# Zero fills in 96 partitions, rounding on ScalarE, best logits found earlier, expert weights loaded together, and a joining stage in steps of two tiles

## The chip, the cores and the metric

The kernel runs on one core of a Trainium2 chip. The metric is device time in microseconds of one execution of the whole program.

## What is computed

Two layers over 8192 tokens of width 256. `_L0_attn_ref`, `_L1_attn_ref` and the two `_ffn_ref` are an attention with phases, a two-way state scan, and two mixtures of experts (8 experts with top 2, 32 experts with top 1).

```python
    x = L0_attn_x
    xn = _layernorm(x, axis=-1)
    x = x + _L0_attn_ref(xn, ...) + _L0_ffn_ref(xn, ...)
    xn = _layernorm(x, axis=-1)
    x = x + _L1_attn_ref(xn, ...) + _L1_ffn_ref(xn, ...)
    return x

def _L0_attn_ref(x, Wk, bk, ...):
    key_phase = jnp.tanh(jnp.einsum('bsd,ed->bse', key, Wkp) + bkp) * phase_scale
    bound_real = value * jnp.cos(key_phase)
    bound_imag = value * jnp.sin(key_phase)
    ...
def _L0_ffn_ref(x, router_w, ...):
    top_k_logits, expert_indices = jax.lax.top_k(logits, K)
    expert_probs = jax.nn.softmax(top_k_logits, axis=-1)
    ...
def _L1_attn_ref(x, ...):
    out_fwd = _mamba2(x, ...)
    x_rev = jnp.flip(x, 1)
    out_bwd = _mamba2(x_rev, ...)
    return out_fwd + jnp.flip(out_bwd, 1)
```

## The kernel before

The program runs in stages, each a block of five engine programs that ends in a barrier: normalise, route, attend, experts of layer 0, join (`combine_l0`), route, forward mixer, experts of layer 1, backward mixer. The tokens are cut into 64 tiles of 128. Tokens are scattered to a buffer of expert rows, which is filled with zeros in the first stage, and the results are gathered back in the joining stage. There each tile's two expert rows are gathered by GpSimd, added to the residual, normalised, turned and multiplied by the next layer's router and step weights. Within a stage, engines are ordered by semaphores, and each engine works at its own lag behind the newest tile. Matrix operands are split into a high and a low part, and three products are summed.

Of the kernel before, what the change touches and what calls it, by code (L numbers as in the profile page):

```python
# [252 lines left out]
def normalise_l0(nc, env, x, xn, mv, std1, logits, buf0, rows0, zeros, zeroed, router_w, rb_rows, first, attn_w, cols0, bo_rows):  # L253
# [6 lines left out]
    with ExitStack() as ctx:  # L260
# [17 lines left out]
        routed, logit = Steps(sem("routed"), 1), Steps(sem("logit"), 1)  # L278
# [5 lines left out]
        with nc.Block() as block:  # L284
            @block.sync
            def _(sp):
                for g in range(ITEMS):
                    sp.dma_start(x_in[:, g * TILES:(g + 1) * TILES, :], x[g * R:(g + 1) * R, :].rearrange("(t p) d -> p t d", p=P)).then_inc(x_loaded[g], 16)
                    if g == 1:
                        sp.dma_start(rw[:], router_w.rearrange("(k p) e -> p k e", p=P)).then_inc(consts, 16)  # L290
                        sp.dma_start(rb[:], rb_rows).then_inc(consts, 16)
                first.load(sp, attn_w, cols0, bo_rows, weights_loaded)
                sp.wait_ge(zeros_set, 1)
                share = rows0 // 32
                part = share // ZERO_ROWS
# [24 lines left out]
            def _(dve):  # L320
# [25 lines left out]
                for stage in (norm, centred, logit):  # L346
# [45 lines left out]
def attend_l0(nc, env, xn, mv, std1, w, res0, buf0, buf1, rows1, picks, zeros, zeroed):  # L392
# [8 lines left out]
    with ExitStack() as ctx:  # L401
# [4 lines left out]
        half_pi, tri = sb("half_pi", [P, 1]), sb("tri", [P, P])  # L406
# [18 lines left out]
        angles, sines = Steps(sem("angles"), 2), Steps(sem("sines"), 3)  # L425
# [9 lines left out]
        with nc.Block() as block:  # L435
# [20 lines left out]
            def _(pool):  # L456
                p = nc.gpsimd
                p.memset(half_pi[:], HALF_PI).then_inc(made, 1)
                p.memset(tri[:], 1.0).then_inc(made, 1)
                pool.wait_ge(made, 2)  # L460
                p.affine_select(out=tri[:], in_=tri[:], compare_op=ALU.is_ge, fill=0.0, base=0,
                                pattern=[[1, P]], channel_multiplier=-1).then_inc(made, 1)
                pool.wait_ge(made, 3)
# [17 lines left out]
                def send(it):  # L481
                    if it.g == 0:
                        pool.wait_ge(zeroed, 16 * 32)
# [14 lines left out]
            def _(dve):  # L498
# [7 lines left out]
                def angle(it):  # L506
                    dve.wait_ge(scaled.sem, scaled.at(it.g))
                    dve.wait_ge(angles.sem, angles.at(it.g - 1))
# [51 lines left out]
            def _(act):  # L560
# [11 lines left out]

                def z_first(it):
# [12 lines left out]
                def sine(g):  # L586
# [5 lines left out]
                    a.activation(to[:, :, 1, :], lane[:], ACT.Sin, scale=FULL_TURN).then_inc(sines.sem, 1)  # L592
# [9 lines left out]
                for stage in (high, tanhs, z_high, base, sines):  # L602
                    stage.open(act)
                act.wait_ge(made, 4)
                unrolled(DEPTH, ITEMS, (1, x_high), (2, tanh), (8, z_first), (8, residual), (4, two_sines))

            @block.tensor
            def _(pe):
                t_ = nc.tensor
                pe.wait_ge(made, 4)  # L610
# [67 lines left out]
def route(nc, env, name, logits, experts, choices, segments, cap, expert_rows, trash, picks, beside=None):  # L678
# [8 lines left out]
    with ExitStack() as ctx:  # L687
        sb = lambda n, s, d=F32: ctx.enter_context(nc.sbuf_tensor(f"{name}_{n}", s, d))
        ps = lambda n, s, d=F32: ctx.enter_context(nc.psum_tensor(f"{name}_{n}", s, d))
        best = sb("best", [P, NT, 8]); which = sb("which", [P, NT, 8], U32); which_f = sb("which_f", [P, NT, 8])  # L690
# [16 lines left out]
        with nc.Block() as block:  # L707
# [20 lines left out]
            def _(dve):  # L728
# [13 lines left out]
                for t in range(NT):  # L742
                    done(v.max(best[:, t, :], logits[:, t, :]))
                settle()
                for t in range(NT):
                    done(v.max_index(which[:, t, :], best[:, t, :], logits[:, t, :]))
                settle()
# [176 lines left out]
def experts_l0(nc, env, buf, out_buf, w_fc, w_gate, w_proj, bias_cols, bias_rows):  # L924


    with ExitStack() as ctx:
# [6 lines left out]
        raw = sb("raw", [P, KD * H0])  # L934
# [14 lines left out]
        first_loaded, first_split = sem("first_loaded"), sem("first_split")  # L949
# [15 lines left out]
        def weight(e, n):  # L965
            return (w_fc, w_gate, w_proj)[n][bass.ds(e, 1)].rearrange("o (k p) h -> p (o k) h", p=P)

# [5 lines left out]
        with nc.Block() as block:  # L973
# [37 lines left out]
            def _(dve):  # L1011
# [48 lines left out]
                for stage in (x_low, glu, h_high, added):  # L1060
                    stage.open(dve)
                dve.wait_ge(consts, 32)
                for n in range(3):
                    dve.wait_ge(first_loaded, 16 * n + 16)
                    v.tensor_copy(wt[0][0][:, n, :], raw[:]).then_inc(w_high, 1)
                    dve.wait_ge(w_high, n + 1)
                    v.tensor_tensor(wt[1][0][:, n, :], raw[:], wt[0][0][:, n, :].bitcast(F32), ALU.subtract).then_inc(first_split, 1)
# [27 lines left out]
            def _(act):  # L1095
# [32 lines left out]
                for n in range(3):  # L1128
                    if n:
                        act.wait_ge(first_split, n)  # L1130
                    act.dma_start(raw_as(n), weight(0, n)).then_inc(first_loaded, 16)
                for stage in (x_high, gated, silu):
                    stage.open(act)
                pipelined(act, 5, ITEMS, UN, (1, set_bias), (1, hidden), (0, high_x))
# [55 lines left out]
def combine_l0(nc, env, out0, picks, res0, res1, xn1, xt1, head_w, logits1, dt_raw, NT):  # L1190

# [3 lines left out]
    SL = 4  # L1195
    with ExitStack() as ctx:
# [6 lines left out]
        res_in = slots("res_in", [P, D])  # L1203
        at = [slots(f"at{k}_", [P, 1], U32) for k in range(2)]
        got = [slots(f"got{k}_", [P, D]) for k in range(2)]
        x1 = slots("x1", [P, D]); part = slots("part", [P, D])
        stats = slots("stats", [P, 6]); mv = slots("mv", [P, 2]); var = slots("var", [P, 1]); rstd = slots("rstd", [P, 1])
        xn = slots("xn", [P, D]); res = slots("res", [P, D])
        xt = slots("xt", [P, 2, KD, P], F32R)
        pT = [ps(f"pT{i}", [P, KD, P]) for i in range(SL)]; pH = [ps(f"pH{i}", [P, NO]) for i in range(2)]  # L1210
        w_loaded = sem("w_loaded"); w_split = sem("w_split")
        loaded, gathered = sems("loaded"), sems("gathered")
        xn_stored, res_stored, xt_stored = sems("xn_stored"), sems("res_stored"), sems("xt_stored")
        indexed = Steps(sem("indexed"), 2)
        first, summed = Steps(sem("first"), 1), Steps(sem("summed"), 1)
        norm = Steps(sem("norm"), 3)
        center_s = Steps(sem("center"), 1)
        root, both = Steps(sem("root"), 1), Steps(sem("both"), 1)
        turned = Steps(sem("turned"), 1); high = Steps(sem("high"), 1); low = Steps(sem("low"), 1)
        heads = Steps(sem("heads"), 1); kept = Steps(sem("kept"), 1)  # L1220
        with nc.Block() as block:
            @block.sync
            def _(sp):
                sp.dma_start(w_raw[:], head_w.rearrange("(k p) e -> p k e", p=P)).then_inc(w_loaded, 16)

                def load(it):
                    row = at_row(sp, it, P)
                    sp.wait_ge(first.sem, first.at(it.g - SL))
                    Carrier.carry(sp)
                    sp.dma_start(res_in[it.lane][:], res0[bass.ds(row, P), :]).then_inc(loaded[it.lane], 16)  # L1230

                def store(it):
                    row = at_row(sp, it, P)
                    sp.wait_ge(center_s.sem, center_s.at(it.g))
                    Carrier.carry(sp)
                    sp.dma_start(xn1[bass.ds(row, P), :], xn[it.lane][:]).then_inc(xn_stored[it.lane], 16)

                def store_sum(it):
                    row = at_row(sp, it, P)
                    sp.wait_ge(both.sem, both.at(it.g))  # L1240
                    Carrier.carry(sp)
                    sp.dma_start(res1[bass.ds(row, P), :], res[it.lane][:]).then_inc(res_stored[it.lane], 16)

                def store_turned(it):
                    row = at_row(sp, it, P)
# [4 lines left out]
                    sp.dma_start(xt1[bass.ds(row, P)], xt[it.lane][:].bitcast(F32)).then_inc(xt_stored[it.lane], 16)  # L1250

                pipelined(sp, 8, NT, SL, (0, load), (5, store), (5, store_sum), (6, store_turned))
                for s in range(SL):
                    for q in (xn_stored, res_stored, xt_stored):
                        sp.wait_ge(q[s], 16 * NT // SL)

            @block.gpsimd
            def _(pool):
                p = nc.gpsimd

                def index(it):

                    if it.again_lane:
                        pool.wait_ge(gathered[it.lane], it.turn * 32)
                        Carrier.carry(pool)
                    for k in range(2):
                        p.tensor_copy(at[k][it.lane][:], picks[k].read[:, bass.ds(it.g, 1)]).then_inc(indexed.sem, 1)

                def gather(it):
                    pool.wait_ge(indexed.sem, indexed.at(it.g))  # L1270
                    Carrier.carry(pool)
# [6 lines left out]
                def rstd_x(it):  # L1278
                    pool.wait_ge(norm.sem, norm.at(it.g))
                    pool.wait_ge(center_s.sem, center_s.at(it.g - SL))  # L1280
                    p.tensor_tensor(rstd[it.lane][:], var[it.lane][:], env.neg_half[:, 0:1], ALU.pow).then_inc(root.sem, 1)

                for stage in (indexed, root):
                    stage.open(pool)
# [1046 lines left out]
```

## Time and profile before

| what | value |
|---|---|
| time, median of 3 runs | 4478.58 us (4475.17 to 4482.28) |
| the profiled execution's own time | 4476.98 us |
| its span | 4475.2 us |
| TensorE busy, share of the span | 82% |
| VectorE, ScalarE, GpSimd busy | 55%, 38%, 44% |
| mean granted TensorE clock | 0.936 |
| DMA share and rate, 0 to 40 us | 0.84, 270 GB/s (highest slice 348) |
| DMA share and rate, 120 to 160 us | 0.19, 79 GB/s; no engine busy |
| joining stage, 2250 to 2400 us: granted clock, DMA share | 0.50, 0.82 to 0.83 |
| same stretch, per 50 us: VectorE, GpSimd busy | 37 to 38, 43 us |
| forward mixer, 2600 to 3200 us: ScalarE's wait for the gate's product | 182.0 us, 49 times |

The busy share is an average over stages with different limits, so a stretch is read by itself. An engine that idles before a row has its releaser named in brackets, or behind the arrow.

### The profile page before, as it was taken

To read this page: it belongs to the slowest core of one execution; us is meant where nothing else is said; L and a number is where in the kernel's file an instruction comes from. 1 tells how busy PE (TensorE), PEld (TensorE's weight loads), DVE (VectorE), ACT (ScalarE), POOL (GpSimd) and SP (SyncE) were. 2 spreads that over 40 slices of the span, in tenths; PEclk is the share of its full clock that TensorE was granted. 3 is DMA by queue.
4 is the path that set the end of the run, shared out by engine and by line. 5 is a ranking of instruction groups with operands and counts; after the bars stand their busy time and mean duration, and the time that the engine had idled before them with its cause. 6 is when DMAs were issued, how large, how long until landed. Compare 5 with 4: busy or idle time off the path is not lost. (4 is left out here: it accounts for less than half of the span.)

```text
span 4475.2 us, 69573 instructions
## 1 busy us (share of the span) xinstructions
PE 3674.4 (82%) x20878; PEld 3011.3 (67%) x20880; DVE 2477.6 (55%) x4973; ACT 1678.5 (38%) x2977; POOL 1983.0 (44%) x1754
## 2 busy tenths in 40 slices
PE   7038895999999999999654399999978859999998
PEld 7025664888888888888543277777767746777776
DVE  4037994333333333333377577777753347777776
ACT  1016662322233322233110355555533335555553
POOL 1028882333334333332486154444536634445444
PEclk9989997999999999999755699999989979999999
DMA  4122332111111111110286122222125521111111
GB/s 148 80 68 79 94 97 79 56 37 47 57 42 50 47 38 56 45 44 27 81 252 202 50 64 66 66 66 66 57 73 158 168 92 49 55 54 53 56 51 34
DMA packets 220449, 336.06 MB, mean 75 GB/s; under 512 B 24816, under 2 KB 162800, under 8 KB 220096
## 3 DMA queue, kind: packets, MB, share of 16 engines
q1 hardware_dynamic: 200208, 279.74, 19.5%
q0 software_dynamic: 18432, 50.36, 3.7%
q10 hardware_dynamic: 1584, 3.15, 0.2%
q8 instruction: 119, 1.95, 0.2%
q14 instruction: 106, 0.87, 0.1%
HBM read 187.98 MB, written 145.16 MB: 74 GB/s over the span
## 5 line engine op out<-in xcount | busy, mean ns | idle before, releaser
L1081 POOL TENSOR_TENSOR m_ht_lo<-m_act,m_ht_hi 128x492 fp32r<-128x492 f32 x320 | 399.0, 1247 | 938.7 <-DVE m_ht_hi L1033 938.7
L1117 ACT ACTIVATE m_gate<-m_pG,m_gate_bias 128x492 f32<-128x492 f32 x320 | 215.3, 673 | 985.6 <-PE m_pG L1160 955.4
L1039 DVE SCALAR_TENSOR_TENSOR m_prod<-m_pH,m_cols,m_gate 128x492 f32<-128x492 f32 x320 | 233.6, 730 | 581.9 <-ACT m_gate L1117 455.5
L1175 PE MATMUL m_pO<-m_w_hi,m_ht_hi 128*123 128x256 f32 x1280 | 370.6, 290 | 48.7 <-POOL m_ht_lo L1081 47.3
L1175 PE MATMUL m_pO<-m_w_hi,m_ht_lo 128*123 128x256 f32 x1280 | 359.7, 281 | 0.0
L1175 PE MATMUL m_pO<-m_w_lo,m_ht_hi 128*123 128x256 f32 x1280 | 359.4, 281 | 0.0
L1858 POOL TENSOR_TENSOR mb_seg_hi<-mb_da_hi,mb_upto 128x1024 fp32r<-128x1024 f32 x64 | 120.8, 1888 | 410.7 <-DVE mb_yz L1964 367.0
L1858 POOL TENSOR_TENSOR mf_seg_hi<-mf_da_hi,mf_upto 128x1024 fp32r<-128x1024 f32 x64 | 120.8, 1888 | 400.3 <-DVE mf_yz L1964 358.7
L1175 PEld LDWEIGHTS m_pO<-m_w_hi,m_ht_hi 128*123 128x123 f32 x1280 | 235.8, 184 | 65.6 <-POOL m_ht_lo L1081 63.7
L1160 PE MATMUL m_pH<-m_xt_hi,m_w_hi 128*128 128x492 f32 x640 | 246.9, 386 | 23.2 <-issue 23.2
L1160 PE MATMUL m_pG<-m_xt_lo,m_w_hi 128*128 128x492 f32 x640 | 251.6, 393 | 0.0
L1160 PE MATMUL m_pH<-m_xt_lo,m_w_hi 128*128 128x492 f32 x640 | 251.2, 392 | 0.0
L1160 PE MATMUL m_pH<-m_xt_hi,m_w_lo 128*128 128x492 f32 x640 | 247.3, 386 | 0.0
L1160 PE MATMUL m_pG<-m_xt_hi,m_w_lo 128*128 128x492 f32 x640 | 246.3, 385 | 0.0
L1160 PE MATMUL m_pG<-m_xt_hi,m_w_hi 128*128 128x492 f32 x640 | 245.6, 384 | 0.0
L1052 DVE TENSOR_TENSOR m_out<-m_pO,m_rows 123x256 f32<-123x256 f32 x160 | 60.5, 420 | 320.8 <-PE m_pO L1175 320.8
L1175 PEld LDWEIGHTS m_pO<-m_w_lo,m_ht_hi 128*123 128x123 f32 x1280 | 236.5, 185 | 0.0
L1175 PEld LDWEIGHTS m_pO<-m_w_hi,m_ht_lo 128*123 128x123 f32 x1280 | 235.7, 184 | 0.0
L1112 ACT ACTIVATE m_act<-m_prod 128x492 f32<-128x492 f32 x320 | 194.1, 607 | 13.1 <-DVE m_prod L1039 13.1
L1921 DVE SCALAR_TENSOR_TENSOR mf_bank<-mf_u,mf_conv,mf_bank 128x512 f32<-128x512 f32 x240 | 179.5, 754 | 25.2 <-ACT mf_bank L2020 19.5
L1921 DVE SCALAR_TENSOR_TENSOR mb_bank<-mb_u,mb_conv,mb_bank 128x512 f32<-128x512 f32 x240 | 179.6, 754 | 25.1 <-ACT mb_bank L2020 19.4
L1033 DVE CAST m_ht_hi<-m_act 128x492 fp32r<-128x492 f32 x320 | 163.4, 511 | 15.5 <-ACT m_act L1112 15.5
(447 smaller groups left out, 10876.3 us busy)
## 6 DMA issues: line engine op xcount, KB each, us to landing
m_raw<-in_w_experts SPq DMA_DIRECT2D x32, 768.0 KB, 4.8
dram_buf<-zeros SPq DMA_DIRECT2D x32, 615.0 KB
m_x_in<-dram_buf SPq DMA_DIRECT2D x40, 492.0 KB
dram_out<-m_out SPq DMA_DIRECT2D x40, 492.0 KB
dram_xt<-c_xt SPq DMA_DIRECT2D x64, 256.0 KB, 3.0
mf_xt<-dram_xt SPq DMA_DIRECT2D x64, 256.0 KB
mb_xt<-dram_xt SPq DMA_DIRECT2D x64, 256.0 KB
dram_buf<-zeros SPq DMA_DIRECT2D x32, 320.0 KB
```

Source lines behind the costliest of these rows:

```text
L1033: v.tensor_copy(ht[0][:, hc, :], act_f[hc % 2][:]).then_inc(h_high.sem, 1)
L1039: v.scalar_tensor_tensor(out=prod[hc % 2][:], in0=pH[hc % 2][:], scalar=cols[:, 0, bass.ds(e, 1), hc:hc + 1].rearrange("p o c -> p (o c)") ...
L1052: i = v.tensor_tensor(out[it.s][0:GP, half * 2 + t, :].unsqueeze(1), pO[half][0:GP, t:t + 1, :], rows_b[0:GP, bass.ds(e, 1), :], ALU.add)
L1081: p.tensor_tensor(ht[1][:, hc, :], act_f[hc % 2][:], ht[0][:, hc, :].bitcast(F32), ALU.subtract).then_inc(h_low.sem, 1)
L1112: a.activation(act_f[hc % 2][:], prod[hc % 2][:], ACT.Silu).then_inc(silu.sem, 1)
L1117: a.activation(gate[hc % 2][:], pG[hc % 2][:], ACT.Identity, bias=gate_bias[u][:, hc:hc + 1]).then_inc(gated.sem, 1)
L1160: last = t_.matmul(bank[hc % 2][:], w(a, u, k, hc), xt[b][it.s][:, k, :], start=(n == 0), stop=(n == 5))
L1175: last = t_.matmul(pO[half][0:GP, t, :], ht[a][:, hc, sub * GP:(sub + 1) * GP], pj(b, u, hc), start=(n == 0), stop=(n == 3 * HC - 1))
L1858: i = p.tensor_tensor(seg[part][it.s][:], source[:, bass.ds(T, 1), :].rearrange("p o h -> p (o h)").unsqueeze(2).to_broadcast([P, NH, P]), ...
L1921: v.scalar_tensor_tensor(out=pB[home(it, c)], in0=u[:, :, c, off:off + P], scalar=conv[:, c, k:k + 1], in1=pB[home(it, c)], op0=ALU.mult, ...
```

## The change

The zeros are written from 96 partitions in 41 transfers instead of 123 partitions in 32. The rounding of the phases moves from VectorE to ScalarE. `max` and `max_index` move from `route` into the two stages ahead of it. The first expert's weights go into separate buffers and ScalarE rounds them. The joining stage works on two tiles at a time, reads its gather indices in place and no longer stores a residual; the forward mixer rebuilds that residual from the fetched row, the means and the spreads.

```diff
 normalise_l0
-                share = rows0 // 32
-                part = share // ZERO_ROWS
-                for n in range(32):
+                part = 96
+                share = part * ZERO_ROWS
+                for n in range(rows0 // share):
                     sp.dma_start(buf0[n * share:(n + 1) * share, :].rearrange("(p r) d -> p (r d)", r=ZERO_ROWS), zeros[0:part, :]).then_inc(zeroed, 16)
+                def find_best(it):
+                    dve.wait_ge(logit.sem, logit.at(it.g))
+                    for t in tiles(it):
+                        i = v.max(best[:, t, :], logits[:, t, :])
+                    i.then_inc(bests.sem, 1)
+                def find_which(it):
+                    dve.wait_ge(bests.sem, bests.at(it.g))
+                    for t in tiles(it):
+                        v.max_index(which[:, t, :], best[:, t, :], logits[:, t, :])
-                unrolled(4, ITEMS, (0, measure), (1, centre), (3, keep))
+                unrolled(6, ITEMS, (0, measure), (1, centre), (3, keep), (4, find_best), (5, find_which))
 attend_l0
-                    v.tensor_scalar(turns[:], lane[:], ROUND, ROUND, ALU.add, ALU.subtract).then_inc(angles.sem, 1)
-                    dve.wait_ge(angles.sem, angles.at(it.g, 1))
-                    v.tensor_tensor(lane[:], lane[:], turns[:], ALU.subtract).then_inc(angles.sem, 1)
+                    v.scalar_tensor_tensor(out=lane[:], in0=turns[:], scalar=ROUND, in1=lane[:], op0=ALU.subtract, op1=ALU.subtract).then_inc(angles.sem, 1)
+                def whole_turns(it):
+                    act.wait_ge(scaled.sem, scaled.at(it.g))
+                    act.wait_ge(angles.sem, angles.at(it.g - 1))
+                    a.activation(turns[:], ph[it.g % PH][:], ACT.Identity, bias=rounder[:, 0:1], scale=1.0).then_inc(rounded.sem, 1)
 experts_l0
-                for n in range(3):
-                    if n:
-                        act.wait_ge(first_split, n)
-                    act.dma_start(raw_as(n), weight(0, n)).then_inc(first_loaded, 16)
+                act.dma_start(raw_as(0), weight(0, 0)).then_inc(first_loaded[0], 16)
+                act.dma_start(raw_gate[:].rearrange("p (k h) -> p k h", h=H0), weight(0, 1)).then_inc(first_loaded[1], 16)
+                for n in range(2):
+                    act.dma_start(out[n][:], weight(0, 2)[:, n * SUB:(n + 1) * SUB, :]).then_inc(first_loaded[2], 16)
+                for n in range(3):
+                    act.wait_ge(first_loaded[n], 16 if n < 2 else 32)
+                    for c, place in staged(n):
+                        i = a.activation(wt[0][0][:, n, c], place, ACT.Copy)
+                    i.then_inc(first_high, 1)
 combine_l0
-    SL = 4
+    SL, G = 4, 2
+    R, ITEMS, DEPTH = G * P, NT // G, 8
-                    for k in range(2):
-                        p.tensor_copy(at[k][it.lane][:], picks[k].read[:, bass.ds(it.g, 1)]).then_inc(indexed.sem, 1)
-                    for k in range(2):
-                        pool.indirect_dma_start(got[k][it.lane][:], None, out0[:, :],
-                                                bass.IndirectOffsetOnAxis(ap=at[k][it.lane][:, 0:1], axis=0)).then_inc(gathered[it.lane], 16)
+                    for n, t in enumerate(tiles(it)):
+                        for k in range(2):
+                            pool.indirect_dma_start(got[k][it.b][:, n, :], None, out0[:, :],
+                                                    bass.IndirectOffsetOnAxis(ap=picks[k].read[:, t:t + 1], axis=0)).then_inc(gathered[it.b], 16)
-                    p.tensor_tensor(rstd[it.lane][:], var[it.lane][:], env.neg_half[:, 0:1], ALU.pow).then_inc(root.sem, 1)
+                    p.tensor_tensor(rstd[:, span(it)], var[:, span(it)], env.neg_half[:, 0:G], ALU.pow).then_inc(root.sem, 1)
-                    sp.dma_start(res1[bass.ds(row, P), :], res[it.lane][:]).then_inc(res_stored[it.lane], 16)
-                    v.tensor_tensor(res[it.lane][:], x1[it.lane][:], xn[it.lane][:], ALU.add).then_inc(both.sem, 1)
-                pipelined(dve, 8, NT, SL, (2, add_first), (4, center), (5, add_both), (2, add_second), (6, low_part), (2, measure), (7, keep), (2, aggregate))
+                unrolled(DEPTH, ITEMS, (3, centre), (2, add_first), (4, low_part), (2, add_second), (2, measure), (5, keep), (6, find_best), (7, find_which))
-                pipelined(pe, 8, NT, SL, (5, turn), (7, project))
+                unrolled(DEPTH, ITEMS, (3, turn), (4, project))
 mixer (forward)
+                def residual(it):
+                    T = tile(it)
+                    act.wait_ge(fetched[it.b], it.grp * 16 + 16)
+                    act.wait_ge(summed.sem, summed.at(it.g - 2))
+                    a.activation(res[it.s][:], row_in[it.b][:], ACT.Identity, bias=mean[:, bass.ds(T, 1), 0:1].rearrange("p o c -> p (o c)"),
+                                 scale=spread[:, bass.ds(T, 1)]).then_inc(based.sem, 1)
-                pipelined(act, DEPTH, NT, 8, (12, keep_turned), (7, activate_second), (6, keep_late), (9, decays_early), (6, keep_early), (8, gates), (11, square),
+                pipelined(act, DEPTH, NT, 8, (12, keep_turned), (7, activate_second), (6, keep_late), (9, decays_early), (6, keep_early), *residuals, (8, gates), (11, square),
```

## Rows read from the trace of the kernel before

**Rows 1.** Timeline, two stretches: start, us, engine, line, operation [idle before <-releaser].
```profile
72.09 189.95 SPq L297 DMA_DIRECT2D dram_buf<-zeros  x24
...
263.16 1.94 PE L232 MATMUL l_turned<-ident,l_raw 128*128 128x128 f32 x8 [168.57 <-PEq L2243]
...
759.49 0.75 PE L1160 MATMUL m_pH<-m_xt_hi,m_w_hi 128*128 128x492 f32 x1 [23.16 <-issue]
```

**Rows 2.** Groups of instructions, joining stage, 2250 to 2400 us: busy us, mean ns.
```profile
L1275 POOL DMA_INDIRECT c_got<-dram_out,c_at x83 | 82.3, 992 | 19.5 <-issue 15.0 <-DVE c_var L1322 4.6
...
L1267 POOL COPY c_at<-pick_read 128x1 uint32 x82 | 23.4, 312 | 0.0
```

**Rows 3.** Groups of instructions, first 620 us, VectorE.
```profile
L510 DVE TENSOR_SCALAR a_turns<-a_ph 128x1024 f32<-128x1024 f32 x27 | 59.6, 2209 | 0.0
...
L746 DVE FIND_INDEX8 r_which<-r_best,logits 128x8 uint32<-128x8 f32 x64 | 8.7, 162 | 0.0
...
L743 DVE MAX8 r_best<-logits 128x8 f32<-128x8 f32 x64 | 4.4, 148 | 0.1
```

More of the change, by code:

```diff
@@ L250, in on_tensor, with normalise_l0 @@
         i.then_inc(self.product, 1)
-def normalise_l0(nc, env, x, xn, mv, std1, logits, buf0, rows0, zeros, zeroed, router_w, rb_rows, first, attn_w, cols0, bo_rows):
+def normalise_l0(nc, env, x, xn, mv, std1, logits, best, which, buf0, rows0, zeros, zeroed, router_w, rb_rows, first, attn_w, cols0, bo_rows):
     TILES = 4
@@ L344, in keep @@
                                     rb[:].unsqueeze(1).to_broadcast([P, TILES, 8]), ALU.add).then_inc(logit.sem, 1)
-                for stage in (norm, centred, logit):
+                def find_best(it):
[7 more added lines that the diff above has]
+                        v.max_index(which[:, t, :], best[:, t, :], logits[:, t, :])
+                for stage in (norm, centred, logit, bests):
                     stage.open(dve)
                 dve.wait_ge(consts, 32)
-                unrolled(4, ITEMS, (0, measure), (1, centre), (3, keep))
+                unrolled(6, ITEMS, (0, measure), (1, centre), (3, keep), (4, find_best), (5, find_which))
                 dve.wait_ge(root.sem, root.at(ITEMS - 1))
@@ L600, in two_sines @@
                         sine(it.g)
-                for stage in (high, tanhs, z_high, base, sines):
+                for stage in (high, tanhs, rounded, z_high, base, sines):
                     stage.open(act)
-                act.wait_ge(made, 4)
-                unrolled(DEPTH, ITEMS, (1, x_high), (2, tanh), (8, z_first), (8, residual), (4, two_sines))
+                act.wait_ge(made, 5)
+                unrolled(DEPTH, ITEMS, (1, x_high), (2, tanh), (3, whole_turns), (8, z_first), (8, residual), (4, two_sines))
             @block.tensor
@@ L675, with route @@
 BF16 = mybir.dt.bfloat16
-def route(nc, env, name, logits, experts, choices, segments, cap, expert_rows, trash, picks, beside=None):
+def route(nc, env, name, logits, experts, choices, segments, cap, expert_rows, trash, picks, beside=None, found=None):
     NT = logits.shape[1]
@@ L689, in route @@
         ps = lambda n, s, d=F32: ctx.enter_context(nc.psum_tensor(f"{name}_{n}", s, d))
-        best = sb("best", [P, NT, 8]); which = sb("which", [P, NT, 8], U32); which_f = sb("which_f", [P, NT, 8])
+        best, which = found or (sb("best", [P, NT, 8]), sb("which", [P, NT, 8], U32)); which_f = sb("which_f", [P, NT, 8])
         number = sb("number", [P, experts]); own = sb("own", [P, choices, NT])
@@ L741, in _ @@
                 done(v.memset(reset[:].rearrange("p e (b t) -> p e b t", b=segments)[:, :, :, 0:1], 0.0))
[L742 to L747, printed above, removed]
+                if not found:
+                    for t in range(NT):
+                        done(v.max(best[:, t, :], logits[:, t, :]))
+                    settle()
+                    for t in range(NT):
+                        done(v.max_index(which[:, t, :], best[:, t, :], logits[:, t, :]))
+                    settle()
                 done(v.tensor_copy(which_f[:], which[:]))
@@ L948, in experts_l0 @@
         consts = sem("consts"); w_loaded = sem("w_loaded")
-        first_loaded, first_split = sem("first_loaded"), sem("first_split")
+        first_loaded = [sem(f"first_loaded{n}") for n in range(3)]; first_high, first_split = sem("first_high"), sem("first_split")
         w_high, w_low = sem("w_high"), sem("w_low")
@@ L966, in weight, with staged @@
             return (w_fc, w_gate, w_proj)[n][bass.ds(e, 1)].rearrange("o (k p) h -> p (o k) h", p=P)
+        def staged(n):
+            if n == 2:
+                half = KD * H0 // 2
+                return [(slice(i * half, (i + 1) * half), out[i][:].rearrange("p t d -> p (t d)")) for i in range(2)]
+            return [(slice(0, KD * H0), (raw, raw_gate)[n][:])]
         def raw_as(n):
@@ L1126, in set_bias @@
                         act.wait_ge(bias_set, e + 1)
[L1128 to L1131 removed]
+                act.dma_start(raw_as(0), weight(0, 0)).then_inc(first_loaded[0], 16)
+                act.dma_start(raw_gate[:].rearrange("p (k h) -> p k h", h=H0), weight(0, 1)).then_inc(first_loaded[1], 16)
+                for n in range(2):
+                    act.dma_start(out[n][:], weight(0, 2)[:, n * SUB:(n + 1) * SUB, :]).then_inc(first_loaded[2], 16)
                 for stage in (x_high, gated, silu):
                     stage.open(act)
+                for n in range(3):
+                    act.wait_ge(first_loaded[n], 16 if n < 2 else 32)
+                    for c, place in staged(n):
+                        i = a.activation(wt[0][0][:, n, c], place, ACT.Copy)
+                    i.then_inc(first_high, 1)
+                act.wait_ge(consts, 32)
                 pipelined(act, 5, ITEMS, UN, (1, set_bias), (1, hidden), (0, high_x))
@@ L1187, with combine_l0 @@
 EPS = 1e-5
-def combine_l0(nc, env, out0, picks, res0, res1, xn1, xt1, head_w, logits1, dt_raw, NT):
+def combine_l0(nc, env, out0, picks, res0, xn1, xt1, head_w, logits1, dt_raw, mv1, std1, best, which, NT):
     NO = head_w.shape[1]
     NE = logits1.shape[2]
-    SL = 4
+    SL, G = 4, 2
+    R, ITEMS, DEPTH = G * P, NT // G, 8
     with ExitStack() as ctx:
@@ L1202, in combine_l0 @@
         w_raw = sb("w_raw", [P, KD, NO]); w = [sb("w_hi", [P, KD, NO], F32R), sb("w_lo", [P, KD, NO], F32R)]
[L1203 to L1208, printed above, removed]
@@ L1209, in combine_l0 @@
-        xt = slots("xt", [P, 2, KD, P], F32R)
-        pT = [ps(f"pT{i}", [P, KD, P]) for i in range(SL)]; pH = [ps(f"pH{i}", [P, NO]) for i in range(2)]
-        w_loaded = sem("w_loaded"); w_split = sem("w_split")
+        res_in = slots("res_in", [P, G, D])
+        got = [slots(f"got{k}_", [P, G, D]) for k in range(2)]
+        x1 = slots("x1", [P, G, D]); part = slots("part", [P, G, D])
+        stats = slots("stats", [P, G, 6]); var, rstd = sb("var", [P, NT]), sb("rstd", [P, NT])
+        xn = slots("xn", [P, G, D])
@@ L1212, in combine_l0 @@
+        xt = slots("xt", [P, G, 2, KD, P], F32R)
+        pT = [ps(f"pT{i}", [P, G, KD, P]) for i in range(SL)]; pH = [ps(f"pH{i}", [P, G, NO]) for i in range(2)]
+        w_loaded = sem("w_loaded"); w_split = sem("w_split"); tail = sem("tail")
         loaded, gathered = sems("loaded"), sems("gathered")
-        xn_stored, res_stored, xt_stored = sems("xn_stored"), sems("res_stored"), sems("xt_stored")
-        indexed = Steps(sem("indexed"), 2)
+        xn_stored, xt_stored = sems("xn_stored"), sems("xt_stored")
@@ L1221, in combine_l0, with tiles, span, rows @@
+        def tiles(it):
+            return range(it.g * G, (it.g + 1) * G)
+        def span(it):
+            return slice(it.g * G, (it.g + 1) * G)
+        def rows(ap, it):
+            return ap[it.g * R:(it.g + 1) * R, :].rearrange("(t p) d -> p t d", p=P)
         with nc.Block() as block:
@@ L1226, in load @@
                 def load(it):
-                    row = at_row(sp, it, P)
                     sp.wait_ge(first.sem, first.at(it.g - SL))
                     Carrier.carry(sp)
-                    sp.dma_start(res_in[it.lane][:], res0[bass.ds(row, P), :]).then_inc(loaded[it.lane], 16)
+                    sp.dma_start(res_in[it.b][:], rows(res0, it)).then_inc(loaded[it.b], 16)
                 def store(it):
-                    row = at_row(sp, it, P)
-                    sp.wait_ge(center_s.sem, center_s.at(it.g))
+                    sp.wait_ge(centred.sem, centred.at(it.g))
                     Carrier.carry(sp)
[L1236 to L1241, printed above, removed]
-                    sp.dma_start(res1[bass.ds(row, P), :], res[it.lane][:]).then_inc(res_stored[it.lane], 16)
+                    sp.dma_start(rows(xn1, it), xn[it.b][:]).then_inc(xn_stored[it.b], 16)
                 def store_turned(it):
-                    row = at_row(sp, it, P)
                     sp.wait_ge(high.sem, high.at(it.g))
@@ L1249, in store_turned @@
                     Carrier.carry(sp)
-                    sp.dma_start(xt1[bass.ds(row, P)], xt[it.lane][:].bitcast(F32)).then_inc(xt_stored[it.lane], 16)
-                pipelined(sp, 8, NT, SL, (0, load), (5, store), (5, store_sum), (6, store_turned))
+                    sp.dma_start(xt1[it.g * R:(it.g + 1) * R].rearrange("(t p) a k q -> p t (a k q)", p=P),
+                                 xt[it.b][:].rearrange("p t a k q -> p t (a k q)").bitcast(F32)).then_inc(xt_stored[it.b], 16)
+                unrolled(DEPTH, ITEMS, (0, load), (3, store), (4, store_turned))
                 for s in range(SL):
-                    for q in (xn_stored, res_stored, xt_stored):
-                        sp.wait_ge(q[s], 16 * NT // SL)
+                    for q in (xn_stored, xt_stored):
+                        sp.wait_ge(q[s], 16 * ITEMS // SL)
             @block.gpsimd
@@ L1293, in _ @@
                 v.tensor_tensor(w[1][:], w_raw[:], w[0][:].bitcast(F32), ALU.subtract).then_inc(w_split, 1)
-                def weight(it, k):
-                    return picks[k].weight[:, bass.ds(it.g, 1)]
                 def add_first(it):
-                    dve.wait_ge(loaded[it.lane], it.turn * 16 + 16)
-                    dve.wait_ge(gathered[it.lane], it.turn * 32 + 32)
+                    dve.wait_ge(loaded[it.b], it.grp * 16 + 16)
+                    dve.wait_ge(gathered[it.b], (it.grp + 1) * 16 * 2 * G)
@@ L1301, in add_first @@
                     dve.wait_ge(summed.sem, summed.at(it.g - SL))
-                    v.scalar_tensor_tensor(out=part[it.lane][:], in0=got[0][it.lane][:], scalar=weight(it, 0), in1=res_in[it.lane][:],
-                                           op0=ALU.mult, op1=ALU.add).then_inc(first.sem, 1)
+                    for n, t in enumerate(tiles(it)):
+                        i = v.scalar_tensor_tensor(out=part[it.b][:, n, :], in0=got[0][it.b][:, n, :], scalar=picks[0].weight[:, t:t + 1],
+                                                   in1=res_in[it.b][:, n, :], op0=ALU.mult, op1=ALU.add)
@@ L1305, in add_second @@
+                    i.then_inc(first.sem, 1)
                 def add_second(it):
                     dve.wait_ge(first.sem, first.at(it.g))
-                    dve.wait_ge(both.sem, both.at(it.g - SL))
-                    v.scalar_tensor_tensor(out=x1[it.lane][:], in0=got[1][it.lane][:], scalar=weight(it, 1), in1=part[it.lane][:],
-                                           op0=ALU.mult, op1=ALU.add).then_inc(summed.sem, 1)
+                    dve.wait_ge(centred.sem, centred.at(it.g - SL))
@@ L1311, in measure @@
+                    for n, t in enumerate(tiles(it)):
+                        i = v.scalar_tensor_tensor(out=x1[it.b][:, n, :], in0=got[1][it.b][:, n, :], scalar=picks[1].weight[:, t:t + 1],
+                                                   in1=part[it.b][:, n, :], op0=ALU.mult, op1=ALU.add)
+                    i.then_inc(summed.sem, 1)
                 def measure(it):
                     dve.wait_ge(summed.sem, summed.at(it.g))
-                    v.bn_stats(stats[it.lane][:], x1[it.lane][:]).then_inc(norm.sem, 1)
@@ L1315, in aggregate @@
-                def aggregate(it):
-                    dve.wait_ge(norm.sem, norm.at(it.g, 1))
-                    dve.wait_ge(center_s.sem, center_s.at(it.g - SL))
+                    dve.wait_ge(norm.sem, norm.at(it.g - SL))
+                    for n in range(G):
+                        v.bn_stats(stats[it.b][:, n, :], x1[it.b][:, n, :]).then_inc(norm.sem, 1)
+                    dve.wait_ge(norm.sem, norm.at(it.g, G))
                     Carrier.carry(dve)
-                    v.bn_aggr(mv[it.lane][:], stats[it.lane][:]).then_inc(norm.sem, 1)
-                    dve.wait_ge(norm.sem, norm.at(it.g, 2))
-                    dve.wait_ge(root.sem, root.at(it.g - SL))
-                    v.tensor_scalar(var[it.lane][:], mv[it.lane][:, 1:2], EPS, None, ALU.add).then_inc(norm.sem, 1)
@@ L1324, in center, with centre @@
-                def center(it):
+                    for n, t in enumerate(tiles(it)):
+                        v.bn_aggr(mv1[:, t, :], stats[it.b][:, n, :]).then_inc(norm.sem, 1)
+                    dve.wait_ge(norm.sem, norm.at(it.g, 2 * G))
+                    v.tensor_scalar(var[:, span(it)], mv1[:, span(it), 1], EPS, None, ALU.add).then_inc(norm.sem, 1)
+                def centre(it):
                     dve.wait_ge(root.sem, root.at(it.g))
                     dve.wait_ge(turned.sem, turned.at(it.g - SL))
-                    dve.wait_ge(both.sem, both.at(it.g - SL))
-                    if it.again_lane:
-                        dve.wait_ge(xn_stored[it.lane], it.turn * 16)
-                    v.tensor_scalar(xn[it.lane][:], x1[it.lane][:], mv[it.lane][:, 0:1], rstd[it.lane][:], ALU.subtract, ALU.mult).then_inc(center_s.sem, 1)
@@ L1332, in add_both @@
-                def add_both(it):
-                    dve.wait_ge(center_s.sem, center_s.at(it.g))
-                    if it.again_lane:
-                        dve.wait_ge(res_stored[it.lane], it.turn * 16)
-                    v.tensor_tensor(res[it.lane][:], x1[it.lane][:], xn[it.lane][:], ALU.add).then_inc(both.sem, 1)
+                    if it.again_b:
+                        dve.wait_ge(xn_stored[it.b], it.grp * 16)
+                    for n, t in enumerate(tiles(it)):
+                        i = v.tensor_scalar(xn[it.b][:, n, :], x1[it.b][:, n, :], mv1[:, t, 0:1], rstd[:, t:t + 1], ALU.subtract, ALU.mult)
@@ L1340, in low_part, with find_best, find_which @@
                     dve.wait_ge(heads.sem, heads.at(it.g - SL))
-                    if it.again_lane:
-                        dve.wait_ge(xt_stored[it.lane], it.turn * 16)
-                    v.tensor_tensor(xt[it.lane][:, 1], pT[it.lane][:], xt[it.lane][:, 0].bitcast(F32), ALU.subtract).then_inc(low.sem, 1)
+                    if it.again_b:
+                        dve.wait_ge(xt_stored[it.b], it.grp * 16)
+                    v.tensor_tensor(xt[it.b][:, :, 1], pT[it.b][:], xt[it.b][:, :, 0].bitcast(F32), ALU.subtract).then_inc(low.sem, 1)
                 def keep(it):
                     dve.wait_ge(heads.sem, heads.at(it.g))
-                    v.tensor_copy(logits1[:, bass.ds(it.g, 1), :], pH[it.s][:, 0:NE].unsqueeze(1))
-                    v.tensor_copy(dt_raw[:, bass.ds(it.g, 1), :], pH[it.s][:, NE:NO].unsqueeze(1)).then_inc(kept.sem, 1)
-                for stage in (first, summed, norm, center_s, both, low, kept):
+                    v.tensor_copy(logits1[:, span(it), :], pH[it.s][:, :, 0:NE])
+                    v.tensor_copy(dt_raw[:, span(it), :], pH[it.s][:, :, NE:NO]).then_inc(kept.sem, 1)
+                def find_best(it):
+                    dve.wait_ge(kept.sem, kept.at(it.g))
+                    for t in tiles(it):
+                        i = v.max(best[:, t, :], logits1[:, t, :])
+                    i.then_inc(bests.sem, 1)
+                def find_which(it):
+                    dve.wait_ge(bests.sem, bests.at(it.g))
+                    for t in tiles(it):
+                        v.max_index(which[:, t, :], best[:, t, :], logits1[:, t, :])
+                for stage in (first, summed, norm, centred, low, kept, bests):
                     stage.open(dve)
-                pipelined(dve, 8, NT, SL, (2, add_first), (4, center), (5, add_both), (2, add_second), (6, low_part), (2, measure), (7, keep), (2, aggregate))
+                unrolled(DEPTH, ITEMS, (3, centre), (2, add_first), (4, low_part), (2, add_second), (2, measure), (5, keep), (6, find_best), (7, find_which))
+                v.tensor_tensor(std1[:], var[:], rstd[:], ALU.mult).then_inc(tail, 1)
+                dve.wait_ge(tail, 1)
+                v.tensor_scalar(std1[:], std1[:], 1.0, None, ALU.add).then_inc(tail, 1)
             @block.scalar
@@ L1371, in turn @@
                 def turn(it):
-                    pe.wait_ge(center_s.sem, center_s.at(it.g))
+                    pe.wait_ge(centred.sem, centred.at(it.g))
                     pe.wait_ge(low.sem, low.at(it.g - SL))
-                    for k in range(KD):
-                        i = t_.transpose(pT[it.lane][:, k, :], xn[it.lane][:, k * P:(k + 1) * P], env.ident[:])
+                    for n in range(G):
+                        for k in range(KD):
+                            i = t_.transpose(pT[it.b][:, n, k, :], xn[it.b][:, n, k * P:(k + 1) * P], env.ident[:])
                     i.then_inc(turned.sem, 1)
@@ L1380, in project @@
                     pe.wait_ge(kept.sem, kept.at(it.g - 2))
-                    n = 0
-                    for k in range(KD):
-                        for a, b in PARTS:
-                            i = t_.matmul(pH[it.s][:], xt[it.lane][:, a, k, :], w[b][:, k, :], start=(n == 0), stop=(n == 5))
-                            n += 1
+                    for t in range(G):
+                        n = 0
+                        for k in range(KD):
+                            for a, b in PARTS:
+                                i = t_.matmul(pH[it.s][:, t, :], xt[it.b][:, t, a, k, :], w[b][:, k, :], start=(n == 0), stop=(n == 5))
+                                n += 1
                     i.then_inc(heads.sem, 1)
@@ L1831, in fetch @@
                 def fetch(it):
-                    row = at_row(sp, it, P)
+                    row = tile(it) * P if isinstance(it.g, int) else sp.snap(tile(it) * P)
                     if it.again_b:
@@ L1894, in place @@
                         Carrier.carry(pool)
-                    p.tensor_copy(at[it.b][:], places.write[:, bass.ds(it.g, 1)]).then_inc(indexed.sem, 1)
+                    p.tensor_copy(at[it.b][:], places.write[:, bass.ds(tile(it), 1)]).then_inc(indexed.sem, 1)
                 def send(it):
@@ L2080, in keep_turned @@
                     a.activation(yt[0][it.s][:], pYT, ACT.Copy).then_inc(y_kept.sem, 1)
-                for stage in (u_kept, halo, silu_z, silu, decayed, y_act, y_kept):
+                def residual(it):
[4 more added lines that the diff above has]
+                                 scale=spread[:, bass.ds(T, 1)]).then_inc(based.sem, 1)
+                residuals = [(11, residual)] if scatter else []
+                for stage in (u_kept, halo, silu_z, silu, decayed, y_act, y_kept, based):
                     stage.open(act)
-                pipelined(act, DEPTH, NT, 8, (12, keep_turned), (7, activate_second), (6, keep_late), (9, decays_early), (6, keep_early), (8, gates), (11, square),
+                pipelined(act, DEPTH, NT, 8, (12, keep_turned), (7, activate_second), (6, keep_late), (9, decays_early), (6, keep_early), *residuals, (8, gates), (11, square),
                           (6, activate_first), (9, decays_late))
@@ L2213, in dram @@
         return nc.dram_tensor("dram_" + name, shape, F32, kind="Internal").ap()
-    res0, res1, res2, xn1 = (dram(n, [T, D]) for n in ("res0", "res1", "res2", "xn1"))
+    res0, res2, xn1 = (dram(n, [T, D]) for n in ("res0", "res2", "xn1"))
     xt1 = dram("xt1", [T, 2, KD, P])
```

87 lines of the change are left out of this document (43 added, 44 removed).

## The prediction

> The program is a row of stages with a barrier between them, so each stage is priced by itself and the gains add.
>
> The largest term is the first barrier. The zero fills are issued in 123 partitions; SyncE is held in issuing them until 262 us, although the stage's last arithmetic ended near 95 us, and TensorE starts the next stage after 168.6 us of idling [rows 1]. Meanwhile only 0.19 of the DMA engines' time is used, at 80 GB/s. With 96 partitions I expect all 16 engines to share the 20.2 MB; at the 348 GB/s that the loads of x reached, that is some 58 us behind loads that end near 35 us. The barrier then falls near 100 us: about -160.
>
> Moving max and its index search into the stages ahead takes 13 us off each routing chain; beside the weight products the first yields perhaps 8, the second 15 [rows 3]. In the attention stage VectorE loses a 2.2 us pass per step [rows 3]; GpSimd, nearly as full, then sets the pace, so I count 1 us in each of 32 steps: -30. The experts' first matmul came at 759.5 us, after three loads in series through one buffer; loaded together they should be ready near 740: -19 [rows 1].
>
> The joining stage takes 3.64 us a tile and is paced by GpSimd: two gathers of 0.99, two index copies of 0.31, one power [rows 2]. Without the copies and with one power for two tiles it comes to about 2.85, with DMA close behind: -47 for 64 tiles. In the forward mixer ScalarE gains some 0.6 us per tile, ahead of a gate for which it waits 3.7 us on TensorE: no cost.
>
> The sum is -160 - 23 - 30 - 19 - 47, about -280.
>
> The strongest way to the other side: the fills still run on three engines and the larger part stays, while ScalarE's added work in attention and mixer delays their loops by 2 us a step; then it ends near 4490.
>
> I predict 4200 us, range 4150 to 4260; faster by over 0.2%: 0.97, within 0.2%: 0.01, slower: 0.02.

## The result, and the profile after

| what | before | after |
|---|---|---|
| time, median of 4 runs | 4477.06 us | 4224.94 us (4218.27 to 4233.26) |
| ratio, 95% interval | | 0.9436 (0.9413 to 0.9459) |
| the profiled execution's span | 4475.2 us | 4217.2 us |
| TensorE busy, share of the span | 82% | 87% |
| mean granted TensorE clock | 0.936 | 0.938 |

The spans differ by 258.0 us. A stage ends where the trace shows the first row of the next one, so the difference can be split by subtraction:

| stage | before, us | after, us | change | forecast |
|---|---|---|---|---|
| normalise, to the first barrier | 263.2 | 98.2 | -165.0 | -160 |
| first routing | 41.7 | 41.4 | -0.3 | -8 |
| attention | 414.3 | 381.9 | -32.4 | -30 |
| experts of layer 0, to the first product | 40.3 | 32.5 | -7.8 | -19 |
| experts of layer 0, the rest | 1433.8 | 1433.0 | -0.8 | 0 |
| joining stage | 247.5 | 209.1 | -38.4 | -47 |
| second routing | 50.1 | 33.6 | -16.5 | -15 |
| forward mixer and experts of layer 1 | 1135.8 | 1140.4 | +4.6 | 0 |
| backward mixer | 848.5 | 847.1 | -1.4 | 0 |

The lines of the timeline after that answer to [rows 1] (start, us, engine, line, operation, idle before; `...` marks lines left out):

```profile
27.66 63.52 SPq L297 DMA_DIRECT2D dram_buf<-zeros  x41
...
97.11 0.19 DVE L364 TENSOR_SCALAR std<-std 128x64 f32<-128x64 f32 x1
...
98.23 1.94 PE L232 MATMUL l_turned<-ident,l_raw 128*128 128x128 f32 x8 [3.69 <-PEq L2286]
...
553.99 0.75 PE L1191 MATMUL m_pH<-m_xt_hi,m_w_hi 128*128 128x492 f32 x1 [10.65 <-issue]
```

SyncE has issued all 41 fills at 91.2 us (27.66 + 63.52), before VectorE's last instruction ends at 97.3, and TensorE starts the next stage at 98.2 after 3.7 us of idling. The queue no longer decides when the barrier falls; the arithmetic does. Before, the same issuing took from 27.6 to 262.0 us:

```profile
27.63 234.41 SPq L297 DMA_DIRECT2D dram_buf<-zeros  x32
```

Busy time by stretch, the fill before and after (us of the stretch, busy us of PE, PEld, DVE, ACT, POOL, then clock, DMA share, GB/s):

```profile
100.00:260.00 160.00, 0.00 (x0) 0.00 (x0) 0.00 (x0) 0.00 (x0) 0.00 (x0) 1.00 0.19 80
```

```profile
45.00:85.00 40.00, 40.00 (x193) 40.00 (x193) 31.72 (x201) 8.18 (x8) 9.12 (x8) 1.00 0.97 305
```

A share of 0.19 is what three of sixteen engines make, each full; 0.97 is nearly all of all sixteen. No engine computed in those 160 us of the kernel before.

The joining stage after, 2030 to 2160 us, groups of instructions, answering to [rows 2]:

```profile
L1297 POOL DMA_INDIRECT c_got<-dram_out,pick_read x90 | 89.8, 998 | 25.5 <-issue 25.5
...
L1302 POOL TENSOR_TENSOR c_rstd<-c_var,neg_half 128x2 f32<-128x2 f32 x22 | 16.1, 731 | 0.5
```

90 gathers in 130 us are 2.89 us a tile, against 3.64 before; GpSimd's 89.8, 25.5, 16.1 and 0.5 us add up to 131.9, about the whole stretch, and it waits there for no other engine, so it most likely still sets the pace; the DMA engines stand at 0.87 beside it, and no run took work from either alone. The first gathers stand at 2196.5 us before and 1990.2 after, the last at 2426.0 and 2174.3: from first to last the gain is 229.5 - 184.1 = 45.4 us. From the last gather to the next stage it takes 14.8 us before and 21.8 after, so 7.0 us are given back at the end, where each step now holds two tiles.

In the first routing, VectorE's wait for the counts, the timeline before and after:

```profile
283.50 1.53 DVE L765 TENSOR_TENSOR_SCAN r_upto_t<-r_reset,r_tot 128x64 f32<-128x64 f32 x8 [4.43 <-PE r_tot L843]
```

```profile
117.84 0.38 PE L859 MATMUL r_tot<-r_chosen,r_ones 128*128 128x512 bf16 x1
118.25 1.53 DVE L781 TENSOR_TENSOR_SCAN r_upto_t<-r_reset,r_tot 128x64 f32<-128x64 f32 x8 [17.28 <-PE r_tot L859]
```

VectorE has no max to find any more [rows 3] and is ready 13 us sooner, but TensorE's program has the weight products ahead of the counts, and the last of them run from 16 to 20 us into the stage in both kernels; the wait grows from 4.4 to 17.3 us and the gain is gone. The second routing has no such products and keeps its 16.5 us. No run changed the order of TensorE's work; this is read from the two traces.

### The profile page after: what moved, and what is told of

Its sections match the earlier page's. It is cut to its first block and busy times, and to the rows that moved or that the text cites. A ratio compares the mean times of both kernels' runs of the same rounds, so it can differ in the third digit from the quotient of the medians.

```text
span 4217.2 us, 66708 instructions
## 1 busy us (share of the span) xinstructions
PE 3661.4 (87%) x20878; PEld 3016.5 (72%) x20880; DVE 2393.1 (57%) x4749; ACT 1742.7 (41%) x3045; POOL 1924.3 (46%) x1595
```

## Experiments

Two theories stood against each other for the main term. One: 123 partitions, 3 x 41, were spread over three DMA engines, and the issuing SyncE held the barrier. The rivals: the barrier is worth less by itself than the 165 us of its stage, or the fills were slow because of their size. Two more runs go to steps of the sum that missed or that the trace could not decide.

### Only the fills in 96 partitions, on the kernel before

```diff
-                share = rows0 // 32
-                part = share // ZERO_ROWS
-                for n in range(32):
+                part = 96
+                share = part * ZERO_ROWS
+                for n in range(rows0 // share):
...
-                        pool.wait_ge(zeroed, 16 * 32)
+                        pool.wait_ge(zeroed, 16 * (E0 * ROWS0 // (96 * ZERO_ROWS)))
```

> The kernel before, with the zero fills alone written from 96 partitions in 41 transfers. Theory: the fills ran on three of sixteen DMA engines because 123 = 3 x 41, and SyncE could not reach the barrier while it was held in issuing them. Then the next stage's first TensorE product comes near 98 us instead of 263, the DMA share in the fill rises from 0.19 to about 0.9, every later stage keeps its length, and the kernel takes about 4312 us (-165). Rival: the first barrier was worth less by itself, because the fills' end or the work moved in the other repairs would hold the program elsewhere; then part of the 165 us returns in a later stage and the kernel takes 4350 us or more.

Measured: 4316.39 us against 4480.22 for the kernel before on the same chip, ratio 0.9629 (0.9610 to 0.9649), so -164 us. Timeline, and busy time in the fill:

```profile
95.99 1.94 PE L232 MATMUL l_turned<-ident,l_raw 128*128 128x128 f32 x8 [1.51 <-PEq L2243]
```

```profile
60.00:90.00 30.00, 30.00 (x145) 30.00 (x145) 15.01 (x62) 6.15 (x6) 4.97 (x4) 1.00 0.97 302
```

The barrier moves by 167 us and the median time by 164, so little of it returns, and about two thirds of the whole gain of 252 us come from the partition count of the fills alone. The attention stage that scatters into the filled rows takes 414.4 us as before (414.3). Not every later stage kept its length in the profiled execution, which with 4326 us was the longest of the four (the others: 4311 to 4317): the forward mixer and the experts of layer 1 took 1148.6 us in place of 1135.8, with a granted clock of 0.95 in place of 0.99 in the experts' part. The changed lines do not touch that stage; what lowered the clock there stays open.

### The fills in 82 partitions, on the kernel before

```diff
-                share = rows0 // 32
-                part = share // ZERO_ROWS
-                for n in range(32):
+                part = 82
+                share = part * ZERO_ROWS
+                for n in range(rows0 // share):
...
-                        pool.wait_ge(zeroed, 16 * 32)
+                        pool.wait_ge(zeroed, 16 * (E0 * ROWS0 // (82 * ZERO_ROWS)))
```

> The kernel before, with the same zeros written from 82 partitions in 48 transfers. Theory: 82 = 2 x 41 spreads over two engines only, so the 20.2 MB go at two thirds of 80 GB/s, 53 GB/s, in some 378 us instead of 252; DMA share near 0.125, the next stage's first product near 390 us, and the time near 4605 us. Rival: the fills were slow because each transfer was large (615 KB) or held many partitions, so that fewer partitions in more and smaller transfers go faster; then the first product comes well before 263 us and the time is well below 4477 us.

Measured: 4604.94 us in one run. Timeline and busy time:

```profile
389.61 1.94 PE L232 MATMUL l_turned<-ident,l_raw 128*128 128x128 f32 x8 [295.05 <-PEq L2243]
```

```profile
120.00:360.00 240.00, 0.00 (x0) 0.00 (x0) 0.00 (x0) 0.00 (x0) 0.00 (x0) 1.00 0.13 53
```

A share of two engines, 53 GB/s, the next stage at 389.6 us: as the theory had it. More and smaller transfers (410 KB in place of 615) from fewer partitions made it slower, while those of 480 KB from 96 partitions were fast, so the rival of size falls.

### Loads of expert rows cut in 112 and 11 partitions, on the kernel after

```diff
-                    sp.dma_start(x_in[it.s][0:GP], buf[bass.ds(row, GR), :].rearrange("(p t) d -> p t d", t=SUB)).then_inc(x_loaded[it.s], 16)
+                    rows_in = buf[bass.ds(row, GR), :].rearrange("(p t) d -> p t d", t=SUB)
+                    for part in (slice(0, 112), slice(112, GP)):
+                        sp.dma_start(x_in[it.s][part], rows_in[part]).then_inc(x_loaded[it.s], 16)
...
-                    pe.wait_ge(x_loaded[it.s], it.q * 16 + 16)
+                    pe.wait_ge(x_loaded[it.s], it.q * 32 + 32)
```

> The kernel after, with each load of expert rows (123 partitions) cut in two transfers, of 112 partitions and of 11. Theory: the experts' start gained 8 us and not 19 because the down weights' last packets lay behind three loads of rows on the same three DMA engines (75 to 80 GB/s from 536 to 548 us). With the rows spread over the engines the down weights land near 537 us, the stage's first product comes some 21 us after the stage's start instead of 32.5, and the kernel takes about 4214 us (-11). Rival: the down weights are late because they are last in their queue and come in two transfers of short rows; then they still land some 26 us after their issue and the time stays within 3 us of 4225.

Measured: 4218.48 us, ratio to the kernel before 0.9416 (0.9397 to 0.9434). That interval overlaps the one of the kernel after (0.9413 to 0.9459), so the whole time does not settle it; the stage's own rows do. First the kernel after, then this run, timeline at the experts' start:

```profile
521.53 0.35 SPq L999 DMA_DIRECT2D m_cols<-in_e_cols  x1
...
548.00 2.00 ACT L1162 ACTIVATE m_w_hi<-m_out 128x1024 fp32r<-128x1024 f32 x2 [11.57 <-DMA m_out<-in_w_proj]
```

```profile
522.14 0.34 SPq L999 DMA_DIRECT2D m_cols<-in_e_cols  x1
...
541.33 2.00 ACT L1164 ACTIVATE m_w_hi<-m_out 128x1024 fp32r<-128x1024 f32 x2 [3.48 <-DMA m_out<-in_w_proj]
...
547.32 0.75 PE L1193 MATMUL m_pH<-m_xt_hi,m_w_hi 128*128 128x492 f32 x1 [9.68 <-issue]
```

The down weights are there 19.2 us after the stage's start instead of 26.5, and the first product comes after 25.2 us instead of 32.5: 7.3 us of the expected 11. The rival, by which they land after some 26 us whatever the rows do, falls. The theory holds in kind and was too large in size: rows, biases and weights, 6 MB in all, now keep all engines busy until 541 us, where the theory had the weights landed near 537.

### GpSimd's addition of the bias left out in the attention stage, on the kernel after

```diff
-                    p.tensor_tensor(lane[:], lane[:], w.bo[:].unsqueeze(1).to_broadcast([P, G, D]), ALU.add).then_inc(biased.sem, 1)
+                    pool.sem_inc(biased.sem, 1)
```

> The kernel after, with GpSimd's addition of the output bias left out in the attention stage (the bias is missing from the sum); this takes 1.27 us of GpSimd from each of 32 steps. Rival, as predicted: GpSimd sets the pace of the attention stage, which then shortens from 382 us by 30 to 40. Theory: TensorE sets it now (263.7 us busy in 270); then the stage shortens by less than 8 us, and GpSimd shows the freed time as idle waiting for ScalarE's tanh.

Measured: 4221.33 us in one run; the attention stage runs from 139.2 to 514.9 us, 375.7 us against 381.9. Busy time in the stage, 170 to 440 us, of the kernel after and then of this run:

```profile
170.00:440.00 270.00, 263.71 (x1254) 181.72 (x1252) 217.52 (x302) 210.96 (x249) 235.77 (x175) 0.98 0.32 98
```

```profile
170.00:440.00 270.00, 264.29 (x1271) 183.79 (x1270) 195.60 (x307) 212.39 (x251) 205.93 (x155) 0.98 0.33 99
```

GpSimd's wait for the tanh in the same stretch (us in total, times, longest), after and in this run:

```profile
POOL a_ph L481 <- ACT a_ph L581: 4.9, 3, 3.2
```

```profile
POOL a_ph L481 <- ACT a_ph L580: 34.6, 14, 3.6
```

GpSimd's busy time falls by 30 us in this stretch and its wait rises by as much; TensorE stays at 264 of 270 us. Of 41 us taken from GpSimd (1.27 x 32) the stage gets 6 shorter, and 5 of these are TensorE's own: its 1664 matmuls took 349.9 us in place of 354.8. GpSimd does not set the pace; TensorE, busy in 98% of the stretch, is the limit that the rows show.

## Why the prediction came out near, and where its steps missed

The kernel went from 4477 to 4225 us, against a forecast of 4200 with a range of 4150 to 4260. The sum's largest term was right in kind and size. Three smaller ones brought 27.5 us less than forecast (the first routing 7.7, the experts' start 11.2, the joining stage 8.6); the barrier, the attention stage and the second routing brought 8.9 us more, so part of the shortfall was made up by misses the other way.

- The first barrier, forecast -160, measured -165. This is the main cause of the outcome: with the zero fills written from 96 partitions, and nothing else changed, the kernel before took 4316 us, -164 of the -252. In 123 partitions the fills used as much as three of sixteen DMA engines (share 0.19, 80 GB/s), in 82 partitions two (0.13, 53 GB/s), in 96 all (0.97, 302 GB/s). The barrier waited for SyncE, which was held in issuing the fills until 262 us; the arithmetic had ended at 95. The Trainium skill, in "DMA: Bandwidth & Descriptors", section "Why a DMA increments its semaphore by 16 and not by 1", says that a transfer takes the largest number of engines up to 16 that divides the slowest dimension of both sides: 3 for 123, 2 for 82, 16 for 96. By that rule the three shares would be 0.19, 0.13 and 1.00, and these traces agree.
- The rate of the new fills was set at 348 GB/s, as the loads of x had reached; they ran at about 300. It cost nothing, since VectorE's work ends the stage at 97 us, later than the issuing at 91.
- The attention stage, forecast -30 because VectorE loses a 2.2 us pass and GpSimd then sets the pace; measured -32.4, by another road. TensorE's wait for VectorE's product nearly went away, 26.9 us in 300 us of the stage before (23 waits, 1.2 us a step) and 1.7 us in 270 after (in total, times, longest):

```profile
PE a_pM L644 <- DVE a_bound L518: 26.9, 23, 1.9
```

```profile
PE a_pM L659 <- DVE a_bound L528: 1.7, 2, 1.1
```

TensorE is then busy 263.7 of 270 us. GpSimd was nearly as full, but did not set the pace: with its addition of the bias left out, 1.27 us in each of 32 steps, the stage shortened by 6 us and not by the 30 to 40 that it would have if GpSimd set it. The size was right with the wrong engine named as the limit, which is luck.
- The first routing, forecast -8, measured -0.3. Finding the best logits earlier takes 13 us off VectorE's chain, and the forecast let the weight products beside it take 5 of these back; they took all 13. VectorE was ready 13 us sooner, but TensorE's program reaches the counts only after the weight products, at the same 20 us into the stage, and VectorE's wait for it rose from 4.4 to 17.3 us. The step that failed is the 8 us: no row of TensorE's order stood behind it. The second routing, with nothing beside it, gained 16.5 us (forecast 15).
- The experts' start, forecast -19, measured -7.8. All weights are asked for at once, but the rows of the experts are loaded in 123 partitions too: from 536 to 548 us the DMA share was 0.20, at 76 GB/s, and the last of the down weights landed 26.5 us after the stage's start. With each load of rows cut in two, of 112 and 11 partitions, they landed after 19.2 us and the first product came 7.3 us sooner. The forecast spoke of the slow transfers for the fills and overlooked them for the rows. What remained of the 11.2 us is 4: even in that run 6 MB of rows, biases and weights kept all engines busy until 541 us, and from the landing to the first product the rounding and splitting took another 6.0 us, with the rows cut and without; together they are more than the forecast's 20.8 us from the stage's start to the first product.
- The joining stage, forecast -47, measured -38.4. Its pace was nearly met: 2.89 us a tile against 2.85 forecast and 3.64 before, with GpSimd busy or issuing throughout in both. But the 2.85 does not follow from the rows that it was to come from: without two copies of 0.31 and with half a power of 0.66 a tile, 3.64 comes down to 2.69, and GpSimd's idle time ahead of a gather, of which there are two a tile, grew from 0.18 to 0.28 us and took 0.2 of that back. Nor is the term 64 times the difference of paces, which is 51. From the first gather to the last the stage gained 45.4 us; the step that failed is the end, which the term left out: after the last gather the stage runs on for 21.8 us instead of 14.8, and each of its steps now carries two tiles.
- The forward mixer, forecast at no cost: its loop took none. From its first convolution to its last it takes 743.1 us before and 742.9 after, and ScalarE's wait ahead of the gate fell from 177.8 to 152.7 us in 580 us, about the 25 us that the added pass takes. The 4.6 us that mixer and experts of layer 1 took longer are no more than this stretch varied without the new pass: with only the fills changed it took 1148.6 us, against 1135.8 before and 1140.4 after. The mixer's last 50 us are 3.3 us longer, where the granted clock was 0.66 for 10 us in place of 1.00 (after, then before):

```profile
3020.00:3030.00 10.00, 10.00 (x42) 7.98 (x43) 4.91 (x9) 2.26 (x5) 3.54 (x3) 0.66 0.12 40
```

```profile
3280.00:3290.00 10.00, 10.00 (x65) 7.45 (x63) 5.71 (x12) 4.07 (x7) 5.58 (x4) 1.00 0.17 52
```

TensorE was busy throughout both stretches and did 42 matmuls in the first (after) and 65 in the second (before). It had idled in part of the 6 us ahead in either kernel, busy 2.8 and 2.7 of them, so what made the clock fall in the one and not in the other stays open. The kernel before with only the fills changed, which has the old mixer, shows 3.2 us more between the stage's start and its last output too (843.3 us against 840.1), so the added pass is not needed for it.
- The other way that the forecast named, fills still on three engines and loops of attention and mixer delayed by 2 us a step, did not come: the fills' share was 0.97, the attention steps got 1 us shorter, and the mixer's loop kept its time. Its 4490 us were too low for its own terms: 2 us in 32 and 64 steps alone are 192 us, against 89 us of gains elsewhere and less than half of the barrier's 160, which comes to over 4500.

## What to carry to other kernels

Try reading a flat DMA share as a number of sixteenths: here 0.19 over a long stretch was what three full engines make and 0.13 two, and then the partition count of the transfer, and its factors, are the first thing to look at, for every transfer of that shape and not for the one found. A barrier also waits for the engine that issues transfers, even if nobody needs their data yet: here 167 us of 263. Price a shortened chain by what the other engines' programs put ahead of its next step, and a pipelined stage by its pace and its two ends.

## What the runs showed of the hardware that was not expected

- SyncE is released before the data is there, with three transfers to go in both kernels with slow fills. From 262 us on, just ahead of the barrier, the kernel before still moved 1.84 MB of fills, three transfers of 615 KB; with 82 partitions it was 1.23 MB from 388.5 us on, three of 410 KB. The main queue in these stretches (packets, MB, share of 16 engines), the kernel before and the one with 82 partitions:

```profile
q1 hardware_dynamic: 369, 1.84, 10.5%
```

```profile
q1 hardware_dynamic: 246, 1.23, 7.1%
```

- VectorE's product of two SBUF tiles took 4.51 us beside a long GpSimd subtraction, and 0.69 us for the same shape without one, in both kernels (after, timeline):

```profile
120.99 4.64 POOL L180 TENSOR_TENSOR l_w_lo<-l_sum,l_w_hi 128x2048 fp32r<-128x2048 f32 x1
...
121.67 4.51 DVE L796 TENSOR_TENSOR r_place<-r_place,r_chosen 128x512 f32<-128x512 f32 x1
...
133.70 0.69 DVE L796 TENSOR_TENSOR r_place<-r_place,r_chosen 128x512 f32<-128x512 f32 x1
```

The Trainium skill, in "GPSIMD Engine Reference", section "Key points", says that GpSimd shares its SBUF interfaces with VectorE and contends with instructions that have two SBUF inputs; the pair of rows agrees. In the attention stage the fused subtraction that replaced two passes, with two SBUF inputs too, shows it on one and the same instruction, whose mean hides two groups:

```profile
L522 DVE SCALAR_TENSOR_TENSOR a_ph<-a_turns,a_ph 128x1024 f32<-128x1024 f32 x25 | 62.0, 2481 | 5.2 <-ACT a_turns L586 5.2
```

The one that starts at 249.44 us in the trace after, 0.3 us before GpSimd's scaling of the phases ends, takes 1.39 us; the next, from 257.78, has that scaling beside it for all of its 2.37 us and takes 3.67. The two kinds alternate through most of the stage.
